# Grouped attention's output projection moved into the expert block, with residual, norm, logits and choice of experts per tile of tokens beside it

## The chip, the cores and the metric

The kernel runs on one core of a Trainium2 chip. The metric is device microseconds (us) of one execution. Engines: TensorE (PE in the profile, its weight loads PEld), VectorE (DVE), ScalarE (ACT), GpSimd (POOL) and SyncE (SP, which issues DMAs).

## The reference, cut to what matters

The program is one layer of a perceiver in four steps on 2 x 256 tokens of width 512: cross attention to 2 x 4096 context rows, self attention with distance bias, then a feed-forward part with grouped attention (32 query heads, 8 key/value heads of width 64, rotary positions, causal) and a mixture of 16 experts of which each token takes 4. The last two end like this:

```
att = softmax(mask(rope(q) @ rope(k).T / 8)) @ v        # [512 tokens, 32 heads * 64]
x1  = x1 + att @ wo                                     # wo: 2048 x 512
h   = x1 * rsqrt(mean(x1 * x1) + 1e-5) * ff_ln_w
logits = h @ wg                                         # 16 per token
gates  = softmax(top4(logits))
moe = sum over chosen e of gate_e * (silu(h @ w1[e]) * (h @ w3[e])) @ w2[e]
out = x + x1 + moe
```

The change touches the lines from `att @ wo` to the choice. All of them are computed in float32; expert matrices and rows are split into a high and a low half of 16 bits.

## The kernel before, in words

The 512 tokens are four tiles of 128 (`QT` = 4). The kernel is a sequence of five blocks; in each, every engine has a written-out list of instructions that wait on semaphores, and a new block begins when all engines have ended the one before. The last two blocks are `gqa_block` (grouped attention) and `moe_block` (experts).

`gqa_block` ends, on TensorE, with the output projection (L1042 to L1045): four tiles of 16 products of 128x128 by 128x512 in float32, each issued as two instructions, so 128 in all; PSUM bank i takes tile i. DVE adds each tile to the residual `m.x1` (L885). SP has loaded `wo` at the block's start and the first matrices `w1`, `w3` of expert 0 behind the last scores.

`moe_block` starts with stages over all four tiles:

- SP issues three loads (w2 of expert 0, both of expert 1), then the stores of the residual base `x + x1` (one per tile, behind POOL's addition at L1146), one store of spare rows, then the loads of experts 2 to 15, each behind the splits that free its buffer.
- POOL makes constants (iotas, masks), the inverse root of the mean square (L113 scales, L115 takes the power), then the four residual bases.
- ACT squares all tiles with a running sum (L1208), splits half of expert 0 (`split_hi13`, L1174), copies the four transposed tiles out of PSUM (L1212), rounds the four tiles to 16 bits (`h_rows`, L1214) and splits the other half.
- DVE normalises four tiles (L1339), makes the low halves of weights (L1248) and rows (L1343), then chooses: logits out of PSUM, the 8 largest, their indices, a comparison with 0 to 15 and a maximum, which gives `chosen`, a mask of 0 and 1 per token and expert.
- TensorE transposes four tiles (L1444), makes the logits (L1450) and, when `chosen` is there, ranks (L1455 to L1460): the position of each token in the list of its expert.

From the ranks DVE makes `at` and, for each visit, a mask `pick` (L1273). A visit gathers up to 128 token rows by multiplying with that mask (`gather`, L1396), runs the expert's two up matrices (`up`, L1420 to L1422) and its down matrix (L1436 to L1438), and adds the rows to the output with an indirect DMA. There are 31 visits: one per expert and up to 15 further ones, whose expert is found at run time and whose weights POOL loads with indirect DMAs. For each of them ACT and DVE split 3 x 2048 columns of weights.

Of the kernel before, what the change touches and what calls it, by code (L numbers as in the profile page):

```python
# [13 lines left out]
F32 = mybir.dt.float32  # L14
# [6 lines left out]
P = 128  # L21
# [99 lines left out]
def queries_block(nc, d, m, ps, r, ctx_in):  # L121
# [10 lines left out]
    vec_step, pool_step = sem("queries_vec_step"), sem("queries_pool_step")  # L132
# [11 lines left out]
    with nc.Block(no_gpsimd_drain=True) as block:  # L144
# [11 lines left out]
        def _(pool):  # L156
            own = Steps(pool_step)
# [15 lines left out]
        def _(dve):  # L173
            own = Steps(vec_step)
# [331 lines left out]
def self_block(nc, d, m, ps, r, g, loaded, prefetch):  # L506
# [7 lines left out]
    vec_step, pool_step, out_read = sem("sa_vec_step"), sem("sa_pool_step"), sem("sa_out_read")  # L514
# [11 lines left out]
    with nc.Block(no_gpsimd_drain=True) as block:  # L526
# [7 lines left out]
        def _(pool):  # L534
            own = Steps(pool_step)
# [10 lines left out]
        def _(dve):  # L546
            own = Steps(vec_step)
# [213 lines left out]
def gqa_block(nc, d, m, ps, r, loaded, prefetch):  # L761
# [8 lines left out]
    oT_ready, out_in_psum, vec_step, pool_step = sem("ga_oT_ready"), sem("ga_out_in_psum"), sem("ga_vec_step"), sem("ga_pool_step")  # L770
    x1_added, negmax_done = sem("ga_x1_added"), sem("ga_negmax_done")
# [13 lines left out]
    with nc.Block(no_gpsimd_drain=True) as block:  # L785
# [9 lines left out]
        def _(pool):  # L795
            own = Steps(pool_step)
# [18 lines left out]
        def _(dve):  # L815
            own = Steps(vec_step)
# [66 lines left out]
            for i in range(QT):  # L883
                dve.wait_ge(out_in_psum, i + 1)
                dve.tensor_tensor(m.x1[:, i, :], m.x1[:, i, :], ps[:, i, :], ALU.add).then_inc(x1_added, 1)  # L885
# [53 lines left out]
        def _(pe):  # L939
# [98 lines left out]
            pe.wait_ge(oT_ready, N)  # L1038
            pe.wait_ge(masked_done, 2 * N)
            pe.wait_ge(m.ga_wo_in, 16)  # L1040
            NC = FH * FD // P
            for i in range(QT):  # L1042
                for c in range(NC):
                    last = pe.matmul(ps[:, i, :], r.oT[:, c, i * P:(i + 1) * P], r.wo[:, c, :], start=c == 0, stop=c == NC - 1)
                last.then_inc(out_in_psum, 1)  # L1045
# [5 lines left out]
def moe_block(nc, d, m, ps, r, first_in):  # L1051
# [14 lines left out]
    vec_step, pool_step = sem("mo_vec_step"), sem("mo_pool_step")  # L1066
# [19 lines left out]
    with nc.Block(no_gpsimd_drain=True) as block:  # L1086
# [22 lines left out]
        def _(pool):  # L1109
            own = Steps(pool_step)  # L1110
# [56 lines left out]
        def _(act):  # L1167
# [42 lines left out]
            for i in range(QT):  # L1210
                act.wait_ge(hT_in_psum, i + 1)
                act.activation(r.hT[:, :, i * P:(i + 1) * P], ps[:, i, :].rearrange("p (c t) -> p c t", c=EC), ACT.Copy).then_inc(hT_ready, 1)  # L1212
            for i in range(QT):
                act.activation(r.h_rows[:, i, 0:E], r.h[:, i, :], ACT.Copy, scale=CTX_SCALE).then_inc(hhi_ready, 1)  # L1214
            split_hi13(0, 1)
# [20 lines left out]
        def _(dve):  # L1236
            own = Steps(vec_step)

            def then(instruction):
                own.mark(instruction)  # L1240
                own.wait(dve)
# [93 lines left out]
            dve.wait_ge(rrms_ready, 1)  # L1335
            dve.wait_ge(ss_ready, QT)
            dve.wait_ge(m.moe_small_in, 16 * m.n_moe_loads)
            for i in range(QT):
                dve.scalar_tensor_tensor(r.h[:, i, :], m.x1[:, i, :], r.rrms[:, i:i + 1], r.ff_w[:, :], ALU.mult, ALU.mult).then_inc(h_ready, 1)  # L1339
            split_lo13(0, 0)  # L1340
            for i in range(QT):
# [3 lines left out]
            split_lo13(0, 1)  # L1345

            dve.wait_ge(logits_in_psum, 1)
            then(dve.tensor_copy(r.logits[:, :, :], ps[:, 4, 0:QT * NEXP].rearrange("p (i e) -> p i e", e=NEXP)))
            for i in range(QT):
                own.mark(dve.max(r.top[:, i, :], r.logits[:, i, :]))  # L1350
            own.wait(dve)
            for i in range(QT):
                own.mark(dve.max_index(r.top_at[:, i, :], r.top[:, i, :], r.logits[:, i, :]))
            own.wait(dve)
            then(dve.tensor_copy(r.top_col[:, :, :], r.top_at[:, :, 0:TOPK]))
            dve.wait_ge(consts_ready, CONSTS)
            then(dve.tensor_tensor(r.is_at[:, :, :, :], spread(spread(r.iota[:, :], 1, TOPK), 1, QT), spread(r.top_col[:, :, :], 3, NEXP), ALU.is_equal))
            dve.tensor_reduce(r.chosen[:, :, :], r.is_at[:, :, :, :].rearrange("p i k e -> p i e k"), AX.X, ALU.max).then_inc(chosen_ready, 1)
# [27 lines left out]
        def _(pe):  # L1386
# [54 lines left out]
            for i in range(QT):  # L1441
                pe.wait_ge(h_ready, i + 1)
                for c in range(EC):
                    last = pe.transpose(ps[:, i, c * P:(c + 1) * P], r.h[:, i, c * P:(c + 1) * P], m.ident[:, :])  # L1444
                last.then_inc(hT_in_psum, 1)
            pe.wait_ge(m.moe_small_in, 16 * m.n_moe_loads)
            for i in range(QT):
                pe.wait_ge(hT_ready, i + 1)
                for c in range(EC):
# [300 lines left out]
```

## Time and profile before

| | |
|---|---|
| three runs | 1587.2, 1587.72 and 1579.92 us, median 1587.2 |
| profiled execution | 1578.09 us, span of its instructions 1576.1 us |
| TensorE busy | 1459.3 us (93% of the span) |
| ACT, DVE, POOL busy | 1078.0, 985.3 and 661.1 us |
| mean granted TensorE clock | 0.964 of full |

The profile is of one execution. Times of instructions are counted from the span's start. A busy share is a mean over the whole program; a stage has to be read by itself. Idle time of an engine matters only where it stands on the chain of waits that ends last.

### The profile page before, as it was taken

Reading aid. Unit: us, or ns where it says so; the run is one execution under the profiler, and the core shown is the slowest. Engines: PE = TensorE matmul, PEld = TensorE weight load, DVE = VectorE, ACT = ScalarE, POOL = GpSimd, SP = SyncE. Lnnn points to the kernel's source line nnn. Section 1 sums busy time; section 2 is a strip of 40 time slices with the busy share of each in tenths; the row PEclk is TensorE's granted clock in tenths of the full one; section 3 lists DMA queues with packets and bytes.
Section 4 is the critical chain, followed back from the end, with each engine's and each line's share of the span. In section 5 each row is a group of like instructions: output and inputs, shape, how many; then the busy total and the mean of one; then the engine's idle time right before and its main releaser. Section 6 shows DMA issues by size and latency. Waiting matters only on the chain. (4 is left out here: it accounts for less than half of the span.)

```text
span 1576.1 us, 37389 instructions
## 1 busy us (share of the span) xinstructions
PE 1459.3 (93%) x15218; PEld 875.7 (56%) x15218; DVE 985.3 (63%) x1791; ACT 1078.0 (68%) x1639; POOL 661.1 (42%) x342
## 2 busy tenths in 40 slices
PE   4899999999999999999996986998889699999997
PEld 2455555555555555455543453556654588888885
DVE  5655556555555555655555574448840699888885
ACT  3688888888888888888884352226740478877785
POOL 1455555555545555555540141244530212135653
PEclk9999999999999999999998978998999699999999
DMA  3111111111511111111104002000010589989996
GB/s 133 49 47 42 49 41 49 42 48 42 180 43 43 47 42 48 42 49 41 48 1 169 1 1 95 13 1 1 1 54 0 194 306 336 352 305 346 329 346 163
DMA packets 36313, 163.12 MB, mean 104 GB/s; under 512 B 4528, under 2 KB 5040, under 8 KB 26416
## 3 DMA queue, kind: packets, MB, share of 16 engines
q1 hardware_dynamic: 27360, 105.43, 19.2%
q0 software_dynamic: 8784, 55.32, 10.8%
q8 instruction: 121, 1.98, 0.5%
q14 instruction: 48, 0.39, 0.1%
HBM read 151.30 MB, written 9.44 MB: 102 GB/s over the span
## 5 line engine op out<-in xcount | busy, mean ns | idle before, releaser
L360 POOL TENSOR_TENSOR krstd<-kvar,neg_half 128x16 f32<-128x16 f32 x128 | 417.7, 3263 | 393.8 <-DVE kvar L375 393.8
L339 ACT ACTIVATE probs<-ps 128x1024 f32<-128x1024 f32 x512 | 495.6, 1024 | 124.4 <-PE ps L468 124.4
L483 PE MATMUL ps<-probs,v 128*17 128x256 f32 x4096 | 245.7, 380 | 0.0
L442 PE MATMUL ps<-w_hi,ctx_hi 128*128 128x512 f16 x512 | 195.3, 381 | 5.3 <-DVE ctx_lo L366 2.8
L444 PE MATMUL ps<-w_hi,ctx_lo 128*128 128x512 f16 x512 | 194.0, 379 | 0.0
L443 PE MATMUL ps<-w_lo,ctx_hi 128*128 128x512 f16 x512 | 194.0, 379 | 0.0
L1420 PE MATMUL ps<-mo_blockT,mo_w_hi 128*128 128x128 f16 x992 | 167.7, 219 | 1.1 <-ACT mo_blockT L1186 1.1
L1422 PE MATMUL ps<-mo_blockT,mo_w_lo 128*128 128x128 f16 x992 | 167.7, 219 | 0.0
L1421 PE MATMUL ps<-mo_blockT,mo_w_hi 128*128 128x128 f16 x992 | 167.7, 219 | 0.0
L483 PEld LDWEIGHTS ps<-probs,v 128*17 128x17 f32 x4096 | 107.4, 97 | 103.3 <-DVE v L386 25.1
L468 PE MATMUL ps<-q,kT 64*128 64x256 f16 x2048 | 157.3, 272 | 4.9 <-ACT probs L339 4.7
L1248 DVE SCALAR_TENSOR_TENSOR mo_w_lo<-mo_w_raw,mo_w_hi 128x2048 f16<-128x2048 f32 x62 | 141.9, 2289 | 24.6 <-ACT mo_w_hi L1174 24.6
L371 DVE TENSOR_REDUCE kss<-ksq 128x16 f32<-128x256 f32 x128 | 53.7, 419 | 163.1 <-ACT ksq L326 163.1
L381 DVE TENSOR_SCALAR kraw<-ps 128x256 f32<-128x256 f32 x128 | 54.3, 424 | 149.2 <-PE ps L444 149.2
L1174 ACT ACTIVATE mo_w_hi<-mo_w_raw 128x2048 f16<-128x2048 f32 x62 | 118.2, 1906 | 21.1 <-DMA mo_w_raw<-in_experts,mo_w_row 21.0
L1119 POOL DMA_INDIRECT out<-mo_y,mo_y_row x31 | 60.4, 1949 | 167.7 <-DMA out<-mo_y,mo_y_row 110.6
L468 PEld LDWEIGHTS ps<-q,kT 64*128 64x128 f16 x2048 | 78.4, 94 | 79.9 <-issue 53.4
L1420 PEld LDWEIGHTS ps<-mo_blockT,mo_w_hi 128*128 128x128 f16 x992 | 97.0, 98 | 1.4 <-ACT mo_blockT L1186 1.4
L1422 PEld LDWEIGHTS ps<-mo_blockT,mo_w_lo 128*128 128x128 f16 x992 | 97.0, 98 | 0.0
L1421 PEld LDWEIGHTS ps<-mo_blockT,mo_w_hi 128*128 128x128 f16 x992 | 97.0, 98 | 0.0
L442 PEld LDWEIGHTS ps<-w_hi,ctx_hi 128*128 128x128 f16 x512 | 49.8, 97 | 78.1 <-issue 29.8
L366 DVE SCALAR_TENSOR_TENSOR ctx_lo<-ctx_raw,ctx_hi 128x512 f16<-128x512 f32 x128 | 90.3, 706 | 1.8 <-ACT ctx_hi L320 1.8
(245 smaller groups left out, 2720.6 us busy)
## 6 DMA issues: line engine op xcount, KB each, us to landing
ctx_raw<-in_ctx SPq DMA_DIRECT2D x128, 256.0 KB, 2.7
mo_w_raw<-in_experts SPq DMA_DIRECT2D x16, 2048.0 KB, 9.5
mo_w_raw<-in_experts SPq DMA_DIRECT2D x16, 1024.0 KB, 9.6
ga_w_raw<-in_ffn_wvkq SPq DMA_DIRECT2D x6, 1024.0 KB, 10.4
ga_wo<-in_ffn_wo SPq DMA_DIRECT2D x1, 4096.0 KB, 12.2
wkv_raw<-in_xattn_wkv SPq DMA_DIRECT2D x1, 2048.0 KB, 11.5
out<-x SPq DMA_DIRECT2D x5, 256.0 KB, 6.8
x<-in_x SPq DMA_DIRECT2D x1, 1024.0 KB, 5.0
```

The source lines that it names most:

```text
L339: act.activation(r.probs[:, (n % 2) * GROUPS + g, :], score_ps[g % 2].rearrange("p a b -> p (a b)"), ACT.Exp, scale=XD ** -0.5).then_inc(e ...
L360: pool.tensor_tensor(r.krstd[:, :], r.kvar[:, :], m.neg_half[:, 0:SH], ALU.pow).then_inc(krstd_done, 1)
L442: pe.matmul(kv_ps, x_hi, r.w_hi[:, at], start=c == 0, stop=False)
L443: pe.matmul(kv_ps, x_hi, r.w_lo[:, at], start=False, stop=False)
L444: last = pe.matmul(kv_ps, x_lo, r.w_hi[:, at], start=False, stop=c == EC - 1)
L468: last = pe.matmul(score_ps[g % 2][:, e, k * S:(k + 1) * S], r.kT[rows, n % KTRING, pair * P:(pair + 1) * P], r.q[rows, at:at + S], start= ...
L483: last = pe.matmul(acc[g // 2][32 * k:32 * k + VW, (g % 2) * S:(g % 2 + 1) * S], r.v[:, n % VRING, g * GH + k, :], r.probs[:, (n % 2) * GR ...
L1174: act.activation(r.w13_hi[v % 2][:, at], r.w13_raw[v % 2][:, at], ACT.Copy, scale=W_SCALE).then_inc(hi13_done, 1)
L1248: dve.scalar_tensor_tensor(r.w13_lo[v % 2][:, at], r.w13_raw[v % 2][:, at], W_SCALE, r.w13_hi[v % 2][:, at], ALU.mult, ALU.subtract).then_ ...
L1420: pe.matmul(out, w_hi, x_hi[:, c * P:(c + 1) * P], start=c == 0, stop=False)
L1421: pe.matmul(out, w_hi, x_lo[:, c * P:(c + 1) * P], start=False, stop=False)
L1422: last = pe.matmul(out, w_lo, x_hi[:, c * P:(c + 1) * P], start=False, stop=c == EC - 1)
```

## The change

- The projection leaves `gqa_block` and becomes the first work of TensorE in `moe_block`. The change of blocks then comes before the projection. DVE's residual sum moves with it.
- TensorE works tile by tile: 8 products of tile i, then the transposes of tile i-1 (`turn_tokens`, into banks 6 and 7), the other 8 products, then the logits of tile i-1. The last tile's transposes and logits follow at the end.
- DVE goes per tile: residual, choice of tile i-1, norm, low half of the rows, and in the first two tiles a split of expert 0. ACT and POOL go per tile as well: square, split, rounding, copy of the transposed tile; inverse root of one column, then the residual base.
- POOL adds the last residual base only after the fourth choice.
- `oT` and `wo` now live on into the expert block, so the second buffers of split weights lie in the place of `oT`, and small tiles behind `wo`. One semaphore per engine counts the steps of all blocks.

```
         @block.gpsimd
...
-            pool.wait_ge(ss_ready, QT)
-            inverse_root_pool(pool, r.rrms[:, :], r.ss[:, :], 1.0 / E, RMS_EPS, QT, m, own).then_inc(rrms_ready, 1)
-
-            for i in range(QT):
+            for i in range(QT):
+                pool.wait_ge(ss_ready, i + 1)
+                inverse_root_pool(pool, r.rrms[:, i:i + 1], r.ss[:, i:i + 1], 1.0 / E, RMS_EPS, 1, m, own).then_inc(rrms_ready, 1)
+                if i == QT - 1:
+                    pool.wait_ge(chosen_ready, QT)
+                pool.wait_ge(x1_added, i + 1)
                 pool.tensor_tensor(m.x[:, i, :], m.x[:, i, :], m.x1[:, i, :], ALU.add).then_inc(base_ready, 1)
...
             for i in range(QT):
+                act.wait_ge(x1_added, i + 1)
                 act.activation(r.h[:, i, :], m.x1[:, i, :], ACT.Square, accum_out=r.ss[:, i:i + 1]).then_inc(ss_ready, 1)
-            split_hi13(0, 0)
-            for i in range(QT):
+                if i < 2:
+                    split_hi13(0, i)
+                act.wait_ge(h_ready, i + 1)
+                act.activation(r.h_rows[:, i, 0:E], r.h[:, i, :], ACT.Copy, scale=CTX_SCALE).then_inc(hhi_ready, 1)
                 act.wait_ge(hT_in_psum, i + 1)
-                act.activation(r.hT[:, :, i * P:(i + 1) * P], ps[:, i, :].rearrange("p (c t) -> p c t", c=EC), ACT.Copy).then_inc(hT_ready, 1)
...
+                act.activation(r.hT[:, :, i * P:(i + 1) * P], ps[:, 6 + i % 2, :].rearrange("p (c t) -> p c t", c=EC), ACT.Copy).then_inc(hT_ready, 1)
...
+            def residual(i):
+                dve.wait_ge(attended, i + 1)
+                dve.tensor_tensor(m.x1[:, i, :], m.x1[:, i, :], ps[:, i, :], ALU.add).then_inc(x1_added, 1)
+
+            def normalise(i):
+                dve.wait_ge(rrms_ready, i + 1)
                 dve.scalar_tensor_tensor(r.h[:, i, :], m.x1[:, i, :], r.rrms[:, i:i + 1], r.ff_w[:, :], ALU.mult, ALU.mult).then_inc(h_ready, 1)
...
+            def choose(i):
+                dve.wait_ge(logits_in_psum, i + 1)
+                dve.tensor_copy(r.logits[:, i, :], ps[:, 4, i * NEXP:(i + 1) * NEXP]).then_inc(logits_read, 1)
+                dve.wait_ge(logits_read, i + 1)
+                then(dve.max(r.top[:, i, :], r.logits[:, i, :]))
+                then(dve.max_index(r.top_at[:, i, :], r.top[:, i, :], r.logits[:, i, :]))
+                then(dve.tensor_copy(r.top_col[:, i, :], r.top_at[:, i, 0:TOPK]))
+                dve.wait_ge(consts_ready, CONSTS)
+                then(dve.tensor_tensor(r.is_at[:, i, :, :], spread(r.iota[:, :], 1, TOPK), spread(r.top_col[:, i, :], 2, NEXP), ALU.is_equal))
+                dve.tensor_reduce(r.chosen[:, i, :], r.is_at[:, i, :, :].rearrange("p k e -> p e k"), AX.X, ALU.max).then_inc(chosen_ready, 1)
+
+            for i in range(QT):
+                residual(i)
+                if i >= 1:
+                    choose(i - 1)
+                normalise(i)
+                rows_lo(i)
+                if i < 2:
+                    split_lo13(0, i)
+            choose(QT - 1)
...
+            pe.wait_ge(m.ga_wo_in, 16)
+            pe.wait_ge(m.moe_small_in, 16 * m.n_moe_loads)
+            NC = FH * FD // P
+            for i in range(QT):
+                for c in range(NC):
+                    if c == NC // 2 and i >= 1:
+                        turn_tokens(i - 1)
+                    last = pe.matmul(ps[:, i, :], g.oT[:, c, i * P:(i + 1) * P], g.wo[:, c, :], start=c == 0, stop=c == NC - 1)
+                last.then_inc(attended, 1)
+                if i >= 1:
+                    logits(i - 1)
+            turn_tokens(QT - 1)
+            logits(QT - 1)
             pe.wait_ge(consts_ready, CONSTS)
-            pe.wait_ge(chosen_ready, 1)
+            pe.wait_ge(chosen_ready, QT)
```

## Rows read from the trace of the kernel before

**Rows 1.** Stages: stretch, then busy us (instructions) per engine, clock, DMA share, GB/s.
```profile
core 0: us, PE busy (x) PEld busy (x) DVE busy (x) ACT busy (x) POOL busy (x), PEclk, DMA share, GB/s
1169.00:1224.30 55.30, 55.19 (x128) 24.24 (x128) 2.07 (x3) 0.06 (x1) 0.00 (x0) 1.00 0.00 0
1224.30:1248.60 24.30, 11.64 (x63) 10.25 (x62) 17.95 (x32) 10.83 (x19) 10.04 (x19) 0.59 0.74 271
...
1340.00:1380.00 40.00, 40.00 (x600) 34.33 (x598) 35.91 (x33) 32.95 (x29) 7.39 (x5) 1.00 1.00 355
```

**Rows 2.** Chain of waits through the seam: start us, us, what.
```profile
1228.44 1.03 POOL mo_rrms L115
1229.50 6.78 DVE mo_h L1339 x4
...
1241.98 2.29 DVE mo_w_lo L1248
1244.27 0.14 DVE mo_logits L1348
...
1246.26 0.59 DVE mo_chosen L1358
...
1247.81 0.70 DVE mo_pick L1273
...
1248.64 3.58 PE ps L1396 x32
...
1258.87 1.80 PE ps L1396 x32
```

**Rows 3.** Timeline at both ends of the projection.
```profile
1168.68 0.38 ACT L928 ACTIVATE ga_oT<-ps 128x256 f32<-128x256 f32 x1 [1.05 <-PE ps L1025]
...
1169.12 55.20 PE L1044 MATMUL ps<-ga_wo,ga_oT 128*128 128x512 f32 x128 [0.47 <-ACT ga_oT L928]
...
1224.35 0.69 DVE L885 TENSOR_TENSOR x<-x,ps 128x512 f32<-128x512 f32 x1 [13.04 <-PE ps L1044]
...
1225.42 0.63 ACT L1208 ACTIVATE mo_h<-x 128x512 f32<-128x512 f32 x1 [56.35 <-PEq L785]
...
1225.95 0.19 ACT L1208 ACTIVATION_READ_ACCUMULATOR mo_h<-x 128x1 f32 x1
```

**Rows 4.** Timeline: four transposes (two places), the logits, a small DVE step.
```profile
1061.50 0.66 PE L975 MATMUL ps<-ident,ga_roped 128*128 128x128 f32 x4 [1.91 <-POOL ga_roped L806]
...
1231.31 1.12 PE L1444 MATMUL ps<-ident,mo_h 128*128 128x128 f32 x4 [6.99 <-DVE mo_h L1339]
...
1237.23 6.85 PE L1450 MATMUL ps<-mo_wg,mo_hT 128*128 128x16 f32 x32
...
1247.55 0.23 DVE L1363 SCALAR_TENSOR_TENSOR mo_at<-ps,mo_chosen 128x64 f32<-128x64 f32 x1 [0.62 <-PE ps L1460]
```

**Rows 5.** Lines of POOL and DVE: ns min/median/max; the power's group from the page.
```profile
L1146 POOL TENSOR_TENSOR x<-x,x x4: 1262/1712/1713, 1229.4 to 1234.0; 128x512 f32<-128x512 f32 x4
...
L1343 DVE SCALAR_TENSOR_TENSOR mo_h_rows<-mo_h,mo_h_rows x4: 681/682/692, 1238.6 to 1240.4; 128x512 f16<-128x512 f32 x4
...
L360 POOL TENSOR_TENSOR krstd<-kvar,neg_half 128x16 f32<-128x16 f32 x128 | 417.7, 3263 | 393.8 <-DVE kvar L375 393.8
```

**Rows 6.** Clock by microsecond: stretch, TensorE busy (instructions), clock, DMA share, GB/s.
```profile
1163.00:1164.00 1.00, 0.83 (x8) 0.84 0.12 49
...
1167.00:1168.00 1.00, 0.43 (x4) 0.95 0.00 0
...
1228.00:1229.00 1.00, 0.00 (x0) 0.77 1.03 426
...
1252.00:1253.00 1.00, 0.22 (x3) 0.79 0.00 0
```

**Rows 7.** Loads of expert 2: issue, landing times of that line, ACT's use.
```profile
1244.36 19.32 SPq L1101 DMA_DIRECT2D mo_w_raw<-in_experts  x2
...
DMA to landing us min/median/max: 8.0/9.5/10.3
...
1263.41 1.90 ACT L1174 ACTIVATE mo_w_hi<-mo_w_raw 128x2048 f16<-128x2048 f32 x1
```

More of the change, by code:

```diff
@@ L1037, in _, with moe_block @@
                     weigh_values(n - 3)
[L1038 to L1041, printed above, removed]
-            for i in range(QT):
[L1043 to L1051, printed above, removed]
+def moe_block(nc, d, m, ps, r, g, first_in):
     sem = lambda name: nc.alloc_semaphore(name)
@@ L1439, in down, with turn_tokens, logits @@
                 last.then_inc(down_done, 1)
-            for i in range(QT):
+            def turn_tokens(i):
                 pe.wait_ge(h_ready, i + 1)
+                if i >= 2:
+                    pe.wait_ge(hT_ready, i - 1)
                 for c in range(EC):
-                    last = pe.transpose(ps[:, i, c * P:(c + 1) * P], r.h[:, i, c * P:(c + 1) * P], m.ident[:, :])
+                    last = pe.transpose(ps[:, 6 + i % 2, c * P:(c + 1) * P], r.h[:, i, c * P:(c + 1) * P], m.ident[:, :])
                 last.then_inc(hT_in_psum, 1)
-            pe.wait_ge(m.moe_small_in, 16 * m.n_moe_loads)
-            for i in range(QT):
+            def logits(i):
                 pe.wait_ge(hT_ready, i + 1)
+                if i >= 1:
+                    pe.wait_ge(logits_read, i)
                 for c in range(EC):
@@ L1623, in build @@
     o.y = [a.take(f"mo_y{k}", [P, E], F32) for k in range(2)]
-    o.rrms = a.take("mo_rrms", [P, QT], F32)
-    o.ss = a.take("mo_ss", [P, QT], F32)
-    o.iota = a.take("mo_iota", [P, NEXP], F32)
-    o.part = a.take("mo_part", [P, 1], F32)
-    o.before = a.take("mo_before", [P, P], F32)
-    o.before16 = a.take("mo_before16", [P, P], F16)
-    o.ones16 = a.take("mo_ones16", [P, P], F16)
-    o.below = a.take("mo_below", [P, NEXP, NEXP], F32)
-    o.logits = a.take("mo_logits", [P, QT, NEXP], F32)
@@ L1652, in build @@
-    o.gate_at = a.take("mo_gate_at", [P, QT, VISITS], F32)
-    o.meta = a.take("mo_meta", [P, QT, VISITS, 3], F16)
+    o.rrms = b.take("mo_rrms", [P, QT], F32)
+    o.ss = b.take("mo_ss", [P, QT], F32)
+    o.iota = b.take("mo_iota", [P, NEXP], F32)
+    o.part = b.take("mo_part", [P, 1], F32)
+    o.before = b.take("mo_before", [P, P], F32)
+    o.before16 = b.take("mo_before16", [P, P], F16)
+    o.ones16 = b.take("mo_ones16", [P, P], F16)
+    o.below = b.take("mo_below", [P, NEXP, NEXP], F32)
@@ new lines, in build @@
+    o.gates = b.take("mo_gates", [P, QT, TOPK], F32)
+    o.gate_sum = b.take("mo_gate_sum", [P, QT], F32)
+    o.extra = b.take("mo_extra", [P, NEXP], F32)
+    o.before_e = a.take("mo_before_e", [P, NEXP, NEXP], F32)
+    o.first = b.take("mo_first", [P, NEXP], F32)
+    o.last = b.take("mo_last", [P, NEXP], F32)
+    o.shift = b.take("mo_shift", [P, NEXP], F32)
+    o.moved = b.take("mo_moved", [P, QT, NEXP], F32)
+    o.row_f = b.take("mo_row_f", [P, QT, TOPK], F32)
+    o.ranks = b.take("mo_ranks", [P, (QT + 1) * NEXP], F32)
@@ L1665, in build @@
     o.w_row = a.take("mo_w_row", [P, VISITS - NEXP], U32)
+    assert a.end <= wo_end
     o.wg, o.ff_w = wg, ff_w
```

112 lines of the change are left out of this document (46 added, 66 removed).

## The prediction

> **What bounds the kernel now.** I read the stages first, then the chain of waits through the seam, then the timeline at its two ends. The table by stage [rows 1] says three things. While the projection runs (1169.0 to 1224.3) TensorE is busy 55.2 of 55.3 us at the full granted clock and the vector engines have next to nothing: DVE 2.1, ACT 0.1, POOL 0.0. In the seam behind it (1224.3 to 1248.6) everything is turned round: TensorE is busy 11.6 of 24.3 us at a mean granted clock of 0.59, while norm, splits and routing run one after the other. In the expert visits that follow TensorE is busy 40.0 of 40 us. So the visits end when TensorE has done its work, and an earlier first gather should bring the end forward by the same time. The seam is the only place where this change can gain much: 24.3 us, 1.5% of the span.
>
> The chain [rows 2] shows what fills it: four norms in a row (6.78 us), the second weight split of expert 0 (2.29 on DVE, behind its ACT half), which stands between logits and choice only because DVE takes its work in order, the choice itself (1244.27 to 1246.85, 2.58 us), the first mask, and the gather at 1248.64. The timeline [rows 3] fixes the ends: the last head is stored at 1169.06, the projection runs 1169.12 to 1224.32, the last residual ends at 1225.04, and the first ACT instruction of the expert block starts at 1225.42. A block change therefore costs 0.38 us from the last engine's end.
>
> **Part 1, entry.** The block change moves ahead of the projection. TensorE now starts 0.06 us after the last head; it will start 0.38 after it: +0.3 us. The same 0.38 behind the projection is part of the 24.3 and goes.
>
> **Part 2, pieces inside the projection.** Three groups of transposes and two groups of logits (tiles 0 and 1; those of tile 2 follow the last product) are put between the 128 projection instructions. Four transposes took 0.66 us at full clock and 1.12 at half [rows 4]. The 32 logit instructions took 6.85 at half, so 8 take 1.71; at full clock I estimate half, 0.86. Sum 3 x 0.66 + 2 x 0.86 = 3.7 us longer; bound above 5.4, with those logits at 1.71.
>
> Do they make TensorE wait? Tile i-1's transposes come half a tile, 55.2/8 = 6.9 us, after its last product. Until then: residual 0.69, square and its read 0.82, inverse root, norm. The inverse root's power took 1.03 for 4 columns and 3.26 for 16 [rows 2, 5], which makes about 0.47 for one; with its scaling step some 0.7. The norm takes at most 1.70 (a quarter of the 6.78). Together 3.9; the previous tile's choice, which DVE does in between, adds at most 1.5 and largely runs beside ACT and POOL. That leaves 1.5 us or more, so I cost this wait at nothing. If the cover went, each microsecond over would be paid three times. The two splits of expert 0 (2.29 each on DVE, less on ACT), POOL's constants and three of four residual bases fit into the 13.8 us of a tile beside it, where those engines now stand idle: nothing.
>
> **Part 3, the tail of tile 3.** Only this stays behind the projection. One choice, for 64 instead of 256 columns, is six dependent steps; a 128x64 DVE step took 0.23 [rows 4], so 1.4 us. The bounds are a quarter of the 2.58 (0.65) and all of it. The path: logits of tile 2 0.86, its choice 1.4, norm 0.68 (the nearest product of the same width without POOL beside it [rows 5]), transposes 1.12, copy 0.60 (as the norm's square, 0.63, less its start), logits 1.71, choice 1.4, ranks 0.70 (1246.85 to 1247.55), positions 0.26, mask to gather 0.83, six handovers of 0.06. That is 9.9. Residual, square and inverse root of tile 3 run beside the first two and take as long (2.3), so they add nothing. I take transposes and logits at half clock: in the seam now the granted clock fell from 2.4 to 1.2 GHz inside 1228 to 1229, when TensorE had stood since 1224.3, and came back only inside 1252 to 1253, after the gather had kept it busy [rows 6]. At full clock they would be 1.3 us shorter.
>
> **Part 4, the last residual base.** POOL now waits for the fourth choice before it adds the last base. Behind it on POOL stands nothing until the indirect loads; behind it on SP stand the last store, the spare rows and the loads of expert 2. It runs beside DVE's first mask. POOL's add took 1.26 alone and 1.71 beside DVE's norms, and these took 1.70 each where a product of that size takes 0.68 [rows 2, 5]. So the mask may lose 0 to 1.0 us; I take 0.5. The Trainium skill, SBUF — State Buffer, section "SBUF: two separate sides", says that a GpSimd operation which reads SBUF and a VectorE one with two SBUF inputs exclude one another for a whole instruction, the first come holding the ports. By that rule the mask would start when the add ends, about 0.4 us late; the trace agrees in kind, with 1.70 against 0.68.
>
> The loads of expert 2 go out at 1244.36 now, 4.3 us ahead of the gather; they will go out about with it. They land in 8.0 to 10.3 us and ACT takes them at 1263.41, 14.8 after the gather [rows 7]: 4 us or more are left. Cost nothing; without that cover it would be at most the 4.5 us by which they are later. The three other early loads move beside the projection, where the DMA engines did nothing [rows 1].
>
> **Sum.** Before: 24.3 from projection to gather. After: 0.3 + 3.7 + 9.9 + 0.5 = 14.4. Gain 9.9 us. With every bound in its favour (choice 0.65 twice, no loss at the mask, full clock in the tail and in the gather, which took 3.58 at half and 1.80 at full [rows 2]) it is 15; with every bound against it (choice 2.58 twice, mask 1.0, logits 5.4 in place of 3.7) 5.3. The profiled execution took 1578.1 us (span 1576.1), 0.6% under the median 1587.2, near the lowest of the three runs; nothing in its seam is special, so I take the gain off the median: 1577 us.
>
> **Rivals.**
> *The clock holds in the tail.* TensorE's pauses there will be 1 to 2.5 us, while now it had stood since 1224.3 when the clock fell. Then transposes, logits and the first gather run at 2.4 GHz: 1.3 + 1.8 more, gain 13, 1574 us. Against it: inside 1163 to 1164 it fell although TensorE was busy 0.83 of that microsecond [rows 6].
> *The small steps cost more than their size.* The choice is made of steps whose time hardly shrinks with width; at 2.58 each, with the mask blocked for 1.0, the gain is about 7; with TensorE also waiting 1 us per tile at the transposes, 4: 1580 to 1583, no measurable change.
> *Given back in the visits.* The later loads of expert 2 (part 4) arrive late because stores of bases and spare rows go out with them. Price up to 4.5: gain 5.4, 1582. For it: the last store now goes out right ahead of them. Against it: 4 us of slack.
> *Slower: the clock falls inside the projection.* Six short pieces (three of transposes, three of logits) break a run that held 2.4 GHz for 55 us. Inside 1163 to 1168 it stayed at half for 3.4 us [rows 6]. If each piece made it fall until the next, 6.9 us later, 41 us would run at half rate and lose 20.6: 1587.2 - 9.9 + 20.6 = 1598. It decides from 20 us at half rate. Against it: the pieces are TensorE work without a pause. The Trainium skill, TensorE: Matmul & The Clock Gate, section "A second HAM failure mode: psum-queue depth-cycling", tells of a kernel whose short idles between groups of matmuls made the clock swing; no run here shows that yet.
>
> **How the numbers follow.** The forecast, gain 8 to 12, gets 0.54; the clock that holds 0.10; small steps 0.18; given back 0.12; the fall 0.06. A measurement here tells about 0.5%, 8 us, from no change. The forecast and the first rival lie above, the next two below: faster 0.64, same 0.30, slower 0.06. The predicted time is the forecast's, 1577. The range: the forecast and the first rival from the median give 1574 to 1579, small steps up to 1583; downwards the kernel may run as the profiled execution did, 9 us lower, which with the forecast gives 1568 and with half a rival more 1566. So 1566 to 1583; the fall and the worst of what is given back stay out.
>
> **What would show it.** In the changed profile: TensorE's projection with its pieces lasting 59 us with no wait at a transpose above 0.3; the norm at 1.7 for tiles 0 to 2 and 0.7 for tile 3; 10 to 11 us from last projection product to first gather, with half clock in it; the first mask above 0.68; the loads of expert 2 out about with the gather and no wait of ACT for them. Wrong would make it: waits in front of the transposes, a granted clock under 1 within the projection, choices of 2.5 us, or a gather 10 us earlier and an end that is not.

## The result and the profile after

The changed kernel takes 1574.14 us (median of 20 runs, 1567.27 to 1579.05), the kernel before 1583.66 in the same comparison (20 runs): ratio 0.9932, 95% interval 0.9915 to 0.9948. The medians differ by 9.5 us; the ratio makes it 10.8 (8.2 to 13.5 by the interval). Predicted were 1577, a gain of 9.9, and faster. The profiled execution has a span of 1568.2 us against 1576.1, 7.9 less; ahead of the projection, its last attention head already ended 1.15 us later (1170.21 against 1169.06).

First the stages of the changed kernel: projection with its pieces, tail to the first gather, first visit, and 40 us of later visits (us, busy us and instructions by engine, granted clock, DMA share, GB/s). They answer to [rows 1].

```profile
core 0: us, PE busy (x) PEld busy (x) DVE busy (x) ACT busy (x) POOL busy (x), PEclk, DMA share, GB/s
1170.20:1229.00 58.80, 58.28 (x159) 27.58 (x159) 16.31 (x25) 9.45 (x15) 8.53 (x22) 1.00 0.22 85
1229.00:1238.70 9.70, 3.62 (x34) 3.12 (x34) 6.00 (x22) 2.17 (x5) 2.01 (x3) 0.75 0.00 0
1238.70:1250.90 12.20, 11.06 (x132) 10.82 (x133) 4.81 (x10) 6.50 (x5) 0.00 (x0) 0.64 0.61 216
1339.00:1379.00 40.00, 40.00 (x600) 34.33 (x598) 36.00 (x33) 33.15 (x29) 6.87 (x4) 1.00 1.00 351
```

Beside the projection DVE now works 16.3 us, ACT 9.5, POOL 8.5, and TensorE still has 58.28 of 58.80 at full clock. The seam behind it is 9.7 us where it was 24.3. The third row has no counterpart in the prediction: between the first two gathers the clock is 0.64.

The timeline of the changed kernel at the pieces and through the tail answers to [rows 2 to 4] (start us, us, engine, line, operation, idle time before it and its releaser):

```profile
1169.83 0.38 ACT L924 ACTIVATE ga_oT<-ps 128x256 f32<-128x256 f32 x1 [1.05 <-PE ps L1021]
...
1170.72 0.67 PE L1466 MATMUL ps<-ga_wo,ga_oT 128*128 128x512 f32 x1 [0.94 <-PEq L784]
...
1198.70 0.96 PE L1455 MATMUL ps<-mo_wg,mo_hT 128*128 128x16 f32 x8
1199.52 7.11 PE L1466 MATMUL ps<-ga_wo,ga_oT 128*128 128x512 f32 x16
1206.46 0.60 PE L1447 MATMUL ps<-ident,mo_h 128*128 128x128 f32 x4
1206.90 7.03 PE L1466 MATMUL ps<-ga_wo,ga_oT 128*128 128x512 f32 x16
...
1228.84 0.96 PE L1455 MATMUL ps<-mo_wg,mo_hT 128*128 128x16 f32 x8
...
1231.42 0.75 DVE L1333 SCALAR_TENSOR_TENSOR mo_h<-x,mo_rrms,mo_ff_w 128x512 f32<-128x512 f32 x1 [0.16 <-POOL mo_rrms L115]
...
1232.23 0.66 PE L1447 MATMUL ps<-ident,mo_h 128*128 128x128 f32 x4 [2.43 <-DVE mo_h L1333]
1233.57 1.65 PE L1455 MATMUL ps<-mo_wg,mo_hT 128*128 128x16 f32 x8 [0.69 <-ACT mo_hT L1205]
...
1235.26 0.17 DVE L1342 COPY mo_logits<-ps 128x16 f32<-128x16 f32 x1 [1.69 <-PE ps L1455]
...
1236.42 0.26 DVE L1349 TENSOR_REDUCE mo_chosen<-mo_is_at 128x16 f16<-128x64 f32 x1
...
1237.65 0.93 DVE L1263 TENSOR_TENSOR mo_pick<-mo_place,mo_at 128x512 f16<-128x512 f32 x1
...
1238.72 3.57 PE L1397 MATMUL ps<-mo_pick,mo_h_rows 128*128 128x128 f16 x32 [1.37 <-DVE mo_pick L1263]
...
1250.72 1.95 PE L1397 MATMUL ps<-mo_pick,mo_h_rows 128*128 128x128 f16 x32
```

Counted from the end of the last head's store (1170.21 here, 1169.06 before), the first gather starts at 68.51 us where it started at 79.58: 11.07 earlier. The second follows 12.00 behind the first where it followed 10.23 behind. The reason is in the clock by the microsecond, which answers to [rows 6]:

```profile
1233.00:1234.00 1.00, 0.43 (x4) 0.43 (x4) 0.56 (x1) 0.52 (x1) 0.00 (x0) 0.94 0.00 0
...
1247.00:1248.00 1.00, 1.00 (x17) 1.00 (x15) 0.48 (x1) 0.00 (x0) 0.00 (x0) 0.74 0.04 16
```

Before, 2.4 GHz came back inside 1252 to 1253, 3.4 to 4.4 us after the gather began and about when it was over. Now it comes back inside 1247 to 1248, 8.3 to 9.3 us behind the start of the gather, and the first up products run at 1.2 GHz until then. From the second block on both kernels keep step: 139.4 us to block 15 and 176.1 from there to the end, in these two executions.

Two more views answer to [rows 5] and [rows 7]: the line of the norm (ns min/median/max), with tile 1's norm and POOL's add in time, and the loads of expert 2.

```profile
L1333 DVE SCALAR_TENSOR_TENSOR mo_h<-x,mo_rrms,mo_ff_w x4: 751/1749/1755, 1187.2 to 1231.4; 128x512 f32<-128x512 f32 x4
...
1201.23 1.27 POOL L1136 TENSOR_TENSOR x<-x,x 128x512 f32<-128x512 f32 x1
...
1201.31 1.75 DVE L1333 SCALAR_TENSOR_TENSOR mo_h<-x,mo_rrms,mo_ff_w 128x512 f32<-128x512 f32 x1 [0.17 <-POOL mo_rrms L115]
...
1238.98 0.38 SPq L1089 DMA_DIRECT2D mo_w_raw<-in_experts  x1
...
1255.43 1.90 ACT L1164 ACTIVATE mo_w_hi<-mo_w_raw 128x2048 f16<-128x2048 f32 x1
```

### The profile page after: what moved, and what is told of

It reads as the page before. It is cut to its first block and busy times, and to the rows that moved or that the text cites. A ratio compares the mean times of both kernels' runs of the same rounds, so it can differ in the third digit from the quotient of the medians.

```text
span 1568.2 us, 37415 instructions
## 1 busy us (share of the span) xinstructions
PE 1455.7 (93%) x15218; PEld 874.3 (56%) x15218; DVE 987.7 (63%) x1803; ACT 1079.3 (69%) x1639; POOL 660.6 (42%) x348
## 5 line engine op out<-in xcount | busy, mean ns | idle before, releaser
L1421 PE MATMUL ps<-mo_blockT,mo_w_hi 128*128 128x128 f16 x992 | 169.6, 220 | 1.1 <-ACT mo_blockT L1176 1.1
L1422 PE MATMUL ps<-mo_blockT,mo_w_hi 128*128 128x128 f16 x992 | 169.6, 221 | 0.0
L370 DVE TENSOR_REDUCE kss<-ksq 128x16 f32<-128x256 f32 x128 | 53.7, 419 | 162.9 <-ACT ksq L325 162.9
L1107 POOL DMA_INDIRECT out<-mo_y,mo_y_row x31 | 54.7, 1766 | 154.9 <-DMA out<-mo_y,mo_y_row 124.6
```

Of the source, the lines that this page charges most:

```text
L1421: pe.matmul(out, w_hi, x_hi[:, c * P:(c + 1) * P], start=c == 0, stop=False)
L1422: pe.matmul(out, w_hi, x_lo[:, c * P:(c + 1) * P], start=False, stop=False)
```

## Experiments

All times below that are called "block" are worked out from each trace in one way: start of ACT's copy of gathered block k out of PSUM, less the end of the last head's store. A block is where a gain of the seam can be followed through the visits. In the clock column 1228 stands for the microsecond from 1228 to 1229.

| kernel | block 0 | block 1 | block 15 | from there to the end | clock falls, returns inside (us) | ratio to before, 95% |
|---|---|---|---|---|---|---|
| before | 83.19 | 91.63 | 230.99 | 176.05 | 1228, 1252 | |
| changed | 72.12 | 82.50 | 221.90 | 176.09 | 1233, 1247 | 0.9932 (0.9915 to 0.9948) |
| changed, again | 72.10 | 82.50 | 221.87 | 178.08 | 1233, 1247 | 0.9909 (0.9876 to 0.9942) |
| changed, third | 72.43 | 82.66 | 222.02 | 174.87 | 1233, 1247 | 0.9944 (0.9917 to 0.9971) |
| moved only | 81.36 | 91.81 | 236.00 | 180.72 | 1228, 1255 | 0.9990 (0.9958 to 1.0022) |
| split last | 83.13 | 91.57 | 234.63 | 180.05 | 1228, 1252 | 0.9998 (0.9972 to 1.0024) |
| norms beside | 70.14 | 78.58 | 217.95 | 176.52 | 1231, 1238 | 0.9899 (0.9846 to 0.9951) |
| norms beside, again | 72.13 | 82.51 | 221.87 | 177.42 | 1230, 1247 | 0.9917 (0.9888 to 0.9945) |
| mask clear | 72.13 | 82.06 | 221.49 | 175.25 | 1231, 1245 | 0.9944 (0.9923 to 0.9965) |
| unused products | 69.92 | 78.35 | 217.75 | 180.00 | no fall | 0.9906 (0.9873 to 0.9939) |
| unused products, again | 69.93 | 78.36 | 219.37 | 180.61 | no fall | 0.9938 (0.9915 to 0.9962) |
| beside, unused products | 69.64 | 78.08 | 217.54 | 176.09 | 1231, 1234 | 0.9920 (0.9891 to 0.9949) |
| late pieces | 69.97 | 78.41 | 221.80 | 177.69 | 1231, 1238 | 0.9915 (0.9883 to 0.9946) |

The thirteen executions are of two kinds, and they differ before the projection starts. In four of them (the changed kernel three times, norms beside again) the mean granted clock from 1160 to 1170 is 1.00 and the last head ends at 1170.1 to 1170.3. In the other nine it is 0.83 there, and the head ends at 1168.4 to 1169.1. The nearest to the changed kernel among the nine is mask clear. What makes an execution one of the four or of the nine is not known, and a comparison of the seam across the two kinds has to be read with that.

**The changed kernel again, unchanged.**

> The changed kernel once more, for its clock. In its first profile the granted clock fell at 1233.9, as TensorE waited in the tail, and rose only at 1247.5, 8.8 us after the first gather began; in the kernel before it rose 3.6 us after. If that is chance, the distance from first gather to second, 12.2 us there against 10.2 before, comes out elsewhere between 8.5 and 12.5 in another execution, and the gain of the whole with it. If the order of the new tail makes the clock late, it is 12.2 again. The rest as in the first profile: 58.3 us from first to last projection product, 9.7 from there to the first gather. Time: 0.993 of before.

Block 1 came at 82.50 to the hundredth, the second gather 12.01 behind the first, the clock back inside 1247 to 1248. What is given back in the first visit is no chance of one execution; all three executions of this kernel are of the four, though, and mask clear, which is of the nine, gives back less (its second gather is 11.55 behind the first).

**Moved only.** Projection, residuals, constants and bases in the expert block, but the old order behind the products: all norms, all transposes, all logits, one choice. Of the edit, TensorE's part:

```
             for i in range(QT):
                 for c in range(NC):
-                    if c == NC // 2 and i >= 1:
-                        turn_tokens(i - 1)
                     last = pe.matmul(ps[:, i, :], ...)
                 last.then_inc(attended, 1)
-                if i >= 1:
-                    logits(i - 1)
-            turn_tokens(QT - 1)
-            logits(QT - 1)
+            for i in range(QT):
+                turn_tokens(i)
+            for i in range(QT):
+                logits(i)
```

> Only the move: the projection runs in the expert block, so block change, POOL's constants, the three early loads and the squares of three tiles are beside it; inverse root, four norms, splits, transposes, logits and choice follow for all tiles as before. My theory: of the 24.3 us seam only the block change (0.4) and three squares with POOL's constants (2.4) go, the entry costs 0.4: 2 to 3 us gained to the first gather, ratio 0.998 (no change that can be told). Rival: the move with its early loads is most of the gain, 7 us or more: ratio 0.995 or below.

The first block comes 1.83 us earlier than before and the second 0.18 later, since the clock returns only inside 1255 to 1256: ratio 0.9990. The logits last 6.85 us at half clock as in [rows 4]. So moving the projection is worth under 2 us at the gather; the other 9.2 of the 11.07 come from taking the work behind it tile by tile. Which part of that work has to be beside the projection is seen under norms beside.

**The second split of expert 0 last**, in the kernel before.

```
-            split_lo13(0, 1)
             dve.wait_ge(logits_in_psum, 1)
             ...
             dve.tensor_copy(r.ranks[:, :], ps[:, 5, 0:(QT + 1) * NEXP]).then_inc(ranks_read, 1)
+            split_lo13(0, 1)
```

> The kernel before, with one edit: DVE's second weight split of expert 0 goes behind the copy of the ranks, out of the way of the choice. The prediction's remark (the split stands between logits and choice only because DVE takes its work in order) makes it worth up to 2.3 us: the choice would start at once when the logits end, and the first gather come 77.3 us after the last head in place of 79.58. My reading since: the logits themselves, at half clock, end 0.19 us before that split does, so the gather moves by 0.2 us, to 79.4, and the time is the same (ratio 0.999 to 1.001). The split is then late for the first up products only if they start less than 2.3 us after it; they start about 4 after the gather, so no.

DVE now stands and waits for the logits, and block 0 moves by 0.06 us. The choice and the split of that kernel:

```profile
1243.98 0.23 DVE L1347 COPY mo_logits<-ps 128x64 f32<-128x64 f32 x1 [3.00 <-PE ps L1450]
...
1248.36 2.28 DVE L1248 SCALAR_TENSOR_TENSOR mo_w_lo<-mo_w_raw,mo_w_hi 128x2048 f16<-128x2048 f32 x1
```

The split filled a wait of 3.0 us for the logits; it did not make one. The chain in [rows 2] names whichever of two nearly equal ends came last.

**Norms beside.** All four norms, transposes and logits beside or directly behind the projection, so that TensorE has them without a long wait; the choice in one piece. Of the edit, TensorE's part:

```
-                    if c == NC // 2 and i >= 1:
-                        turn_tokens(i - 1)
...
+            for i in range(QT - 1):
+                turn_tokens(i)
+            logits(0)
+            turn_tokens(QT - 1)
+            for i in range(1, QT):
+                logits(i)
```

> Transposes, logits and choice stay behind the projection, the choice in one piece for all four tiles; residual, square, inverse root, norm, rounding and splits run per tile beside it as in the change. My theory: it is the norms and splits beside the projection that pay, and TensorE has 3.2 us free behind it anyway, while it waits for the last norm. So the projection is shorter by the 2.9 us of pieces, the tail ends its choice about 8.7 us after the last product in place of 7.7: 1 to 2 us faster than the change, ratio to before 0.991 to 0.993. Rival: the tile-by-tile choice is what pays; then four tiles of transposes, logits and choice in the tail cost 1.3 + 3.2 + 1.2 us more than the change, less the 2.9: 3 us slower than the change, ratio 0.995.

> The kernel with norms beside the projection and the choice in one piece, unchanged, on the same chip as the changed kernel itself. Its blocks ran 3.9 us ahead of the changed kernel's from visit 1 to 15 in the profiles. If that reaches the end, its median is 2 to 5 us under the changed kernel's in the same call; if the second half of the visits gives it back, the two medians agree within 2.

In the first execution block 0 comes at 70.14 and block 1 at 78.58, 3.9 ahead of the changed kernel. In the second, of the same program, they come at 72.13 and 82.51, as in the changed kernel. First the clock before the projection, the logits of tiles 1 to 3 and the microseconds of the fall and the return in the first execution:

```profile
1160.00:1170.00 10.00, 6.65 (x38) 4.32 (x39) 2.09 (x3) 3.72 (x13) 4.04 (x10) 0.83 0.33 120
...
1228.04 2.75 PE L1464 MATMUL ps<-mo_wg,mo_hT 128*128 128x16 f32 x24
...
1231.00:1232.00 1.00, 0.00 (x0) 0.00 (x0) 0.93 (x12) 0.00 (x0) 0.00 (x0) 0.69 0.00 0
...
1238.00:1239.00 1.00, 0.74 (x11) 0.56 (x8) 0.23 (x1) 0.23 (x1) 0.00 (x0) 0.90 1.09 377
```

and the same places of the second:

```profile
1160.00:1170.00 10.00, 6.50 (x58) 4.26 (x54) 4.86 (x9) 5.50 (x22) 4.48 (x6) 1.00 0.53 200
...
1229.53 4.37 PE L1464 MATMUL ps<-mo_wg,mo_hT 128*128 128x16 f32 x24
...
1230.00:1231.00 1.00, 1.00 (x9) 1.00 (x8) 0.12 (x1) 0.84 (x2) 0.00 (x0) 0.69 0.00 0
...
1247.00:1248.00 1.00, 1.00 (x17) 1.00 (x15) 0.39 (x1) 0.00 (x0) 0.00 (x0) 0.78 0.00 0
```

In one the clock fell after the logits and came back within the gather; in the other it fell while they ran, which stretched them by 1.6 us, and came back 9 us later on the clock of the trace. The kernel did not decide between the two, and the difference was there before its seam began. Against an execution of its own kind it is 3.5 us ahead at block 1 (78.58, mask clear 82.06) or level (82.51, the changed kernel 82.50). The two executions ran on different chips, but the timed runs on the second chip alone spread as wide, from 1564.4 us at a mean clock of 0.970 to 1576.4 at 0.961.

The Trainium skill, TensorE: Matmul & The Clock Gate, section "Part 1: The HAM clock gate (the "warmup" mystery)", says that one kernel has a different number of slow products at its start from run to run. The trace agrees in the middle of a kernel: half clock lasted from 1231 to 1238 in one execution and from 1230 to 1247 in the other.

The first gather starts at 66.90 and 68.52 us after the last head, against 68.51 in the changed kernel, though all transposes, all logits and the whole choice stand behind the projection. So the rival, 3 us slower, fails: it is residual, norm and splits beside the projection that pay, and neither the pieces inside it nor the choice tile by tile is needed for that. Timed beside the changed kernel, this kernel's median is 1571.4 and the other's 1575.3, with overlapping intervals: an advantage of some 4 us is possible and not shown.

**Mask clear.** The last residual base waits for the first mask.

```
                 if i == QT - 1:
-                    pool.wait_ge(chosen_ready, QT)
+                    pool.wait_ge(pick_ready, 1)
```

> The changed kernel, with POOL's last residual base held until the first mask is made, so that POOL's add no longer runs beside it. If the two keep each other from the data, the mask takes 0.69 in place of 0.93 and the gather starts 68.25 us after the last head in place of 68.51. If the mask is long for another reason (its first use of the place table, say), it stays at 0.93 and the gather at 68.5. The last store and the loads of expert 2 go out about 1.3 us later, at 1.5 us behind the gather; ACT takes them 16.7 us behind it, so no wait. If that cover is thinner than I think, ACT waits. Time as the changed kernel's within 0.3% either way.

```profile
1232.03 1.89 PE L1455 MATMUL ps<-mo_wg,mo_hT 128*128 128x16 f32 x8 [0.69 <-ACT mo_hT L1205]
...
1236.34 0.69 DVE L1263 TENSOR_TENSOR mo_pick<-mo_place,mo_at 128x512 f16<-128x512 f32 x1
...
1237.12 1.26 POOL L1136 TENSOR_TENSOR x<-x,x 128x512 f32<-128x512 f32 x1 [7.27 <-DVE mo_pick L1263]
```

Without the add beside it the mask takes 0.69 in place of 0.93: POOL's add cost 0.24. Block 0 is no earlier all the same, because in this execution the clock fell before tile 3's logits, which took 1.89 in place of 1.65. The loads of expert 2 went out at 1240.13, 2.95 us behind the gather and not 1.5, and held nothing up: the cover of 4 us that the prediction gave them was there.

**Unused products.** The changed kernel with 23 products of 512 columns, whose results nobody reads, in TensorE's waits between the last projection product and the first gather.

```
+            pe.wait_ge(hi13_done, 1)
+            fill(10)
             turn_tokens(QT - 1)
+            fill(2)
             logits(QT - 1)
+            fill(6)
...
             last.then_inc(ranks_in_psum, 1)
+            fill(5)
```

> The changed kernel with 23 products more that compute nothing that is used (a bank that is free, operands that are there), put where TensorE waits in the tail: 10 before the last transposes, 2 before the last logits, 6 before the ranks, 5 before the first gather; 5.0 us at full clock in 6.1 us of waits. Theory that the clock costs in the tail: it stays at 2.4 GHz, the last logits take 0.86 in place of 1.65, the first gather 1.8 in place of 3.6, the first up products lose nothing: first gather to second 8.7 us in place of 12.2, in all 4 us faster than the change. Rival: the clock falls all the same, the fill-in then takes twice its time and holds up the real work: 0 to 4 us slower than the change.

> The kernel with 23 unused products once more, unchanged, for another profiled execution. There visits 0 to 15 gained 4.1 us on the changed kernel and visits 16 to 31 lost them. If that loss is chance of the DMAs in one execution, block 15 comes again at 217.8 us after the last head and the way from there to the end is 176 to 178 us, not 180.0: the end 394 to 396. If visits 16 to 31 are paced by their own weight loads, which keep their time whatever the seam does, the end comes again at 397.7 to 400.

In both executions the clock is 1.00 in every microsecond from 1222 to 1262, and the second block comes 4.1 us ahead of the changed kernel's. First gather and the stretch around it:

```profile
1236.38 1.95 PE L1397 MATMUL ps<-mo_pick,mo_h_rows 128*128 128x128 f16 x32 [0.30 <-DVE mo_pick L1263]
...
1228.00:1240.00 12.00, 9.76 (x92) 5.89 (x90) 7.86 (x28) 3.80 (x7) 2.01 (x3) 1.00 0.31 93
```

So the fall of the clock in the tail costs the changed kernel 4.1 us at the second block: 2.2 by the first and 1.9 more in the first visit. Both executions are of the nine; against mask clear, which is so too, it is 3.7 us: 2.2 and 1.5. Neither the end of the profiled execution nor the timed median shows them: from block 15 to the end these two took 180.0 and 180.6 us. The second execution ended 400.0 us after the last head, at the upper edge of what the visits' own pace was to give, but its block 15 at 219.37 fits neither case. Whether that is chance or these visits keep their own time is not settled: other kernels that were as early at block 15 took 176.1 and 176.5 from there (beside with unused products, norms beside), and two that were late took 180.1 and 180.7.

**Beside, with unused products.** Norms beside, the mask clear of the add, 11 unused products behind the logits and 5 behind the ranks.

```
             for i in range(1, QT):
                 logits(i)
+            pe.wait_ge(hi13_done, 1)
+            fill(11)
...
             last.then_inc(ranks_in_psum, 1)
+            fill(5)
```

> All four norms, transposes and logits behind or beside the projection with the choice in one piece (as the run with norms beside), the mask clear of POOL's add, and 16 unused products in TensorE's two waits (11 behind the logits, 5 behind the ranks) so that it does not stand. If TensorE's standing is what the clock falls for, the clock stays at 1.00 from the projection into the visits, the first gather takes 1.8 in place of 3.2, and the second follows 8.4 us behind it in place of 9.69: block 1 is gathered 75.3 us after the last head in place of 78.58 - 0.25 - 1.3 = 77.0 at most. At visit 15 about 216.5 in place of 221.9 of the changed kernel, 14.5 ahead of the kernel before: ratio 0.989 to 0.991 if the second half of the visits keeps it. If that half runs by its DMAs and not by when it is entered, the end is the changed kernel's within its scatter: ratio 0.992 to 0.994.

The expectation failed in its middle step. The 11 products and the clock beside them:

```profile
1230.78 4.17 PE L1471 MATMUL ps<-mo_w_hi,ident 128*128 128x512 f16 x11
...
1231.00:1232.00 1.00, 1.00 (x5) 0.43 (x4) 0.93 (x10) 0.00 (x0) 0.00 (x0) 0.76 0.00 0
1232.00:1233.00 1.00, 1.00 (x3) 0.29 (x2) 0.93 (x7) 0.00 (x0) 0.00 (x0) 0.50 0.00 0
...
1236.43 1.95 PE L1410 MATMUL ps<-mo_pick,mo_h_rows 128*128 128x128 f16 x32
```

The clock fell inside 1231 to 1232 although TensorE was busy in every part of it, as it had been since 1227.7 with transposes and logits. In the two microseconds from 1225 to 1227 it had been busy for 0.77 and 0.52. At 1.2 GHz the 11 unused products took 4.17 us, where ten had taken 2.32 at full clock in the kernel with unused products, and held up the ranks by about 1.0 us. The clock was back inside 1234 to 1235, and gather and first up products ran at 2.4 GHz. Block 1, at 78.08, is the earliest of all, by 0.3 us, though not the 75.3 expected, and the ratio, 0.9920, lies among the changed kernel's. "TensorE stands, so the clock falls" is therefore too simple a theory; what decides the fall is not shown.

**Late pieces.** Logits of tile 1 and transposes and logits of tile 2 taken out of the projection and put into TensorE's wait for tile 3's norm; choice tile by tile; mask clear. Of the edit, TensorE's part:

```
-                    if c == NC // 2 and i >= 1:
+                    if c == NC // 2 and 1 <= i < QT - 1:
                         turn_tokens(i - 1)
...
-                if i >= 1:
-                    logits(i - 1)
-            turn_tokens(QT - 1)
-            logits(QT - 1)
+                if i == 1:
+                    logits(0)
+            logits(1)
+            turn_tokens(2)
+            logits(2)
+            turn_tokens(3)
+            logits(3)
```

> The changed kernel with two pieces taken out of the projection and put where TensorE stands behind it: logits of tile 1, transposes and logits of tile 2 run while residual, square and norm of tile 3 are made (3.0 us); the choice stays tile by tile, and the mask is clear of POOL's add. Worked out from the changed kernel's rows: entry 0.5, products 55.2, three pieces inside the projection 0.44 + 0.80 + 0.44 = 1.7, then 3.05 to the norm of tile 3, transposes 0.66, copy 0.60, logits 0.80, choice 1.43, ranks 0.7, positions and mask 0.95, handovers 0.4: the first gather 66.0 us after the last head at full clock, 66.9 if the logits run at half, against 68.51 of the changed kernel and 66.9 of the run with norms beside. If the clock falls as late as in the changed kernel (about 5 us behind the projection), the second gather comes 12 us behind the first; if it falls 1.5 us sooner, as where logits stood packed behind the projection, 9.7 to 11.5. Block 15 at 217 to 219.5 after the last head. Ratio to the kernel before 0.989 to 0.993.

```profile
1230.85 1.20 PE L1464 MATMUL ps<-mo_wg,mo_hT 128*128 128x16 f32 x8 [0.69 <-ACT mo_hT L1210]
...
1235.32 3.43 PE L1406 MATMUL ps<-mo_pick,mo_h_rows 128*128 128x128 f16 x32 [1.14 <-DVE mo_pick L1268]
```

The last head ended at 1168.81, so the gather starts at 66.51, 2.0 us ahead of the changed kernel and between the two values expected; block 1 comes at 78.41. From block 10 to block 15 this execution then took 53.7 us, where the changed kernel takes 49.7, so block 15, at 221.80, missed the 217 to 219.5 expected. It is the earliest first gather found, and its ratio, 0.9915, lies under the 0.9944 that the changed kernel had beside it, without being told apart from it.

**The changed kernel a third time**, beside the last two.

> The changed kernel unchanged, for the comparison in one call: ratio 0.991 to 0.995, the second gather 12.1 us behind the first as in both profiles so far, block 15 at 221.9 after the last head, and from there 175 to 181 to the end.

Block 1 came at 82.66 and block 15 at 222.02, as expected. The second gather is 11.85 behind the first, and the way from block 15 to the end, 174.87, is just under the range.

What the runs leave open is the second half of the visits. From block 15 to the end the thirteen executions took 174.9 to 180.7 us, in no order with how early they got there. In it ACT waits for expert weights that POOL's indirect loads bring; one such wait of the kernel beside with unused products, and of the one with unused products alone:

```profile
1392.99 1.91 ACT L1164 ACTIVATE mo_w_hi<-mo_w_raw 128x2048 f16<-128x2048 f32 x1 [3.28 <-DMA mo_w_raw<-in_experts,mo_w_row]
```

```profile
1394.15 1.91 ACT L1164 ACTIVATE mo_w_hi<-mo_w_raw 128x2048 f16<-128x2048 f32 x1 [4.55 <-DMA mo_w_raw<-in_experts,mo_w_row]
```

Why the wait is 1.3 us longer in one of them was not tried. From block 10 to block 15 there is scatter too: moved only, split last and unused products again took 53.5, 53.2 and 51.3 us there, late pieces 53.7 and all others 49.7. Scatter of this size hides differences of 2 to 4 us between versions of the seam.

One thing goes with the scatter of the timed runs: the mean granted clock of each. Of the 20 runs of the changed kernel, the nine at 0.963 and 0.964 took 1575.4 to 1579.1 us, and the eleven at 0.965 to 0.969 took 1567.3 to 1574.5. Of the six runs of the kernel beside with unused products, two at 0.970 and 0.971 took 1562.0 and 1564.8, four at 0.964 and 0.965 took 1572.9 to 1574.1; its profile is of one of the two. Whether the clock makes these times or follows from waits that make them is not shown.

## Why the prediction was right, and where it was not

The direction was right and the total came out near: 9.9 us predicted, 10.8 measured by the ratio and 9.5 between the medians. The norms, splits and choices of the first three tiles left the seam as said, but one step at the end of the sum failed. The predicted time, 1577, is 2.9 too high mostly because it was taken off a median of three runs, 1587.2; off the 1583.66 of twenty it would have been 1573.8.

By its own steps, in the profiles, from the last head to the first gather:

| step | predicted | measured | from |
|---|---|---|---|
| entry | +0.3 | +0.45 | 0.51 from head to first product, before 0.06 |
| pieces in the projection | +3.7 | +2.92 | 1170.72 to 1228.84 is 58.12, less 55.20 |
| tail, without the mask's loss | 9.9 | 9.64 | 1228.84 to 1238.72 is 9.88, less 0.24 |
| mask beside the add | 0.5 | 0.24 | mask clear: 0.69 in place of 0.93 |
| sum | 14.4 | 13.25 | |
| gain against 24.3 | 9.9 | 11.07 | |
| given back in the first visit | 0 | 1.94 | blocks 0 and 1 of the table |
| gain that reaches block 15 | 9.9 | 9.1 | 230.99 less 221.90 |

**Entry.** The 0.38 was counted from the last engine's end; TensorE needed 0.51 from the store.

**Pieces.** Mis-sized downwards: a group of four transposes delays the next product by 0.44 (1206.46 to 1206.90), not by the 0.66 that it lasts when it stands alone [rows 4]: the rows overlap, as the group's own ends at 1207.06, after the next product's has begun. A group of logits costs 0.82, against the 0.86 estimated. TensorE waited at no transpose: tile 1's norm ended at 1203.06, its transposes began at 1206.46, so the cover was 3.4 us where at least 1.5 was claimed.

**Tail.** The choice of one tile took 1.42 (1235.26 to 1236.68), predicted 1.4; the logits 1.65 at half clock, predicted 1.71. The transposes took 0.66 and not 1.12: the clock fell only inside 1233 to 1234, after them. Residual, square and inverse root of tile 3 did not quite fit beside logits and choice of tile 2: the norm waited 0.16 for them. In all the tail came out 0.26 under its 9.9.

**Mask.** It lost 0.24 of the 0 to 1.0. The norms came as said: 1.75 for tiles 0 to 2, which run beside POOL's add, and 0.75 for tile 3, which does not. The Trainium skill, SBUF — State Buffer, section "SBUF: two separate sides", has one of the two hold the ports for the whole instruction. By that rule tile 1's norm would end at 1201.23 + 1.27 + 0.75 = 1203.25; it ended at 1203.06, so the trace agrees to 0.2 us. For the kernel before it does not: four adds and four norms side by side took 6.9 us (1229.4 to 1236.3 [rows 2, 5]), where one after another they would take 4 x (1.27 + 0.75) = 8.1. There the measurement decides: the two did not shut each other out for whole instructions.

**The step that failed** is the last one of the sum, where an earlier first gather counts in full. The prediction let the clock fall in the tail, priced that up to the first gather, and took the visits behind it as they were. But half clock lasted into the first up products and took back 1.94 of the 11.07. The runs with unused products show it: without a fall the second block comes 4.1 us earlier, at 78.35 (3.7 against mask clear, an execution of the same kind). That the total was nearly right is in part luck, two errors of opposite sign: the seam too dear by 1.2, most of it the pieces (0.8), and the first visit too cheap by 1.9.

**A remark that was wrong** without entering the sum: the second split of expert 0 does not stand between logits and choice only because of DVE's order. With the split last, the choice still began only with the logits' end and the gather came 0.06 us earlier.

**Rivals.** *The clock holds in the tail*: it held for the transposes and not for logits and gather, which is 0.46 of the 3.1 us that the rival put on it. *Small steps cost more*: no, a choice took 1.42. *Given back in the visits*: something was given back, but through the clock; the loads of expert 2 went out at 1238.98, and ACT took them at 1255.43 without a wait. *Slower*: the clock was 1.00 from 1170 to 1229 with all pieces in it. What the Trainium skill, TensorE: Matmul & The Clock Gate, section "A second HAM failure mode: psum-queue depth-cycling", tells of, a clock that swings over short idles, is not seen in that stretch.

## What to carry to other kernels

Moving a block's end under the next block pays by what can be taken apart into tiles and done beside the long stage: the move alone was worth 1.8 us at the first gather, the order tile by tile 9.2, and of that order residual, norm and splits beside the long stage were enough. When a seam gets shorter, follow TensorE's clock until it is back at full, not until the seam ends: here its return moved from about 4 us behind the first gather to about 9, into work that used to run at full rate. And before versions are compared that differ by 2 to 4 us, look at how much two executions of one of them differ, stage by stage, and whether they differ already ahead of the change.

## What was not expected of the hardware

The clock fell inside 1231 to 1232 in a kernel in which TensorE was busy without a gap from 1227.7 to 1236.4. One and the same program had the fall inside 1231 and the return inside 1238 in one execution and inside 1230 and 1247 in another, worth 3.9 us at the second block; the two had differed in clock (0.83 and 1.00) already from 1160 to 1170.

POOL's add took 1.27 us beside one DVE norm that stretched from 0.75 to 1.75, while in the kernel before, beside a row of four norms, it took 1.71 and they 1.70 each [rows 2, 5]: in the one case DVE alone pays, in the other both.
